# Final layer norm inside the experts' block, padding stores on two queues, last tile by halves of its rows

## The edit

In the second attention the stores of fixed padding rows (behind `sum` and behind `xs`) move from behind the last sequence to the front of SyncE's work, and the eight stores behind the experts' tokens are issued four by SyncE and four by ScalarE. In the last tile of the experts TensorE takes the down product of the first 128 rows whole, then that of the other 128. The block `finish` is gone: its loads, statistics, norm and stores stand at the end of the experts' block, the loads behind a wait for the last add, the norm in place in `o`. The inverse root is made by GpSimd with an addition and a power of -0.5, and the shift by a product and a negation; there is no Newton step.

```diff
+        def pad_regions(eng, experts):
+            eng.wait_ge(tail_ready, 1)
+            for e in experts:
+                row = eng.value_load(kept["tail_of"][0:1, e:e + 1], min_val=0, max_val=SPARE - TM)
+                eng.dma_start(hbm["xs"][bass.ds(row, TM)].rearrange("(t p) n -> p t n", p=P), kept["zeros"][:]
+                              ).then_inc(padded, 16)
...
             load_maxima(Step(0, 0, 0, 0, 0))
+            sp.wait_ge(zeros_set, 1)
+            zeros = kept["zeros"]
+            sp.dma_start(hbm["sum"][B * N:].rearrange("(t p) n -> p t n", p=P), zeros[:, :, 0:C]).then_inc(padded, 16)
+            sp.dma_start(hbm["xs"][SPARE:].rearrange("(t p) n -> p t n", p=P), zeros[:]).then_inc(padded, 16)
...
             store_x(last)
-            pad_regions()
+            pad_regions(sp, range(NE // 2))
+            sp.wait_ge(padded, (NE + 2) * 16)
...
             gates(last)
+            pad_regions(act, range(NE // 2, NE))
...
             steps(sp, load, total=NTILE, front=2, back=1)
+            sp.wait_ge(added, NTILE * TMT * 16)
+            for i in range(ROUNDS):
+                sp.dma_start(o[:, part(i)], rows("x2", i)).then_inc(o_loaded[i], 16)
+            for i in range(ROUNDS):
+                sp.wait_ge(out_ready, i + 1)
+                sp.dma_start(rows("out", i), o[:, part(i)]).then_inc(stored, 16)
+            sp.wait_ge(stored, ROUNDS * 16)
...
-                for g in range(MP):
-                    pe.wait_ge(h_split, st.s * MP + (g + 1))
-                    for m in range(g * MM, (g + 1) * MM):
-                        for t in range(TMT):
+                for half in (range(TMT),) if st.before(NTILE - 1) else ((t,) for t in range(TMT)):
+                    for g in range(MP):
+                        pe.wait_ge(h_split, st.s * MP + (g + 1))
+                        for m in range(g * MM, (g + 1) * MM):
+                            for t in half:
...
             steps(act, tile, total=NTILE, front=2, back=1)
+            for i in range(ROUNDS):
+                act.wait_ge(shift_ready, i + 1)
+                for t in range(GROUP * i, GROUP * i + GROUP):
+                    last = nc.scalar.activation(o[:, t], o[:, t], ACT.Identity, bias=shift[:, t:t + 1],
+                                                scale=rstd[:, t:t + 1])
+                last.then_inc(out_ready, 1)
...
             steps(dve, tile, total=NTILE, front=2, back=1)
+            chain = Chain(dve, dve_seq)
+            for i in range(ROUNDS):
+                dve.wait_ge(o_loaded[i], 16)
+                for t in range(GROUP * i, GROUP * i + GROUP):
+                    last = nc.vector.bn_stats(stats[:, t], o[:, t])
+                chain.link(last, apart=True)
+                for t in range(GROUP * i, GROUP * i + GROUP):
+                    last = nc.vector.bn_aggr(mv[:, t], stats[:, t])
+                last.then_inc(stats_ready, 1)
...
             pool.wait_ge(added, NTILE * TMT * 16)
+            chain.link(nc.gpsimd.memset(power[:], -0.5))
+            for i in range(ROUNDS):
+                pool.wait_ge(stats_ready, i + 1)
+                chain.link(nc.gpsimd.tensor_scalar(rstd[:, part(i)], mv[:, part(i), 1], EPS, None, ALU.add))
+                chain.link(nc.gpsimd.tensor_tensor(rstd[:, part(i)], rstd[:, part(i)], power[:], ALU.pow))
+                chain.link(nc.gpsimd.tensor_tensor(shift[:, part(i)], mv[:, part(i), 0], rstd[:, part(i)], ALU.mult))
+                nc.gpsimd.tensor_scalar(shift[:, part(i)], shift[:, part(i)], -1.0, None, ALU.mult).then_inc(shift_ready, 1)
...
         experts(nc, hbm, kept)
-        finish(nc, hbm)
```

More of the change, by code:

```diff
@@ L1085, in store_x @@
                              ).then_inc(x_stored[st.par], 16)
[L1087 to L1098, removed]
             def step(st):
@@ L1720, in experts, with part, rows @@
         gate_ready, added = sem("gate_ready"), sem("added")
-        pool_seq = sem("pool_seq")
+        pool_seq, dve_seq = sem("pool_seq"), sem("dve_seq")
+        o = sb("o", [P, NTOK, C])
+        stats = sb("stats", [P, NTOK, 6])
+        mv = sb("mv", [P, NTOK, 2])
+        rstd = sb("rstd", [P, NTOK])
+        shift = sb("shift", [P, NTOK])
+        power = sb("power", [P, GROUP])
+        o_loaded = [sem(f"o_loaded{i}") for i in range(ROUNDS)]
+        stats_ready, shift_ready, out_ready, stored = (sem(n) for n in ("stats_ready", "shift_ready", "out_ready", "stored"))
         block = ctx.enter_context(nc.Block())
         DM = FM // WDQ
+        def part(i):
+            return slice(i * GROUP, (i + 1) * GROUP)
+        def rows(name, i):
+            return hbm[name].rearrange("b t n -> (b t) n").rearrange("(p i) n -> p i n", p=P)[:, part(i)]
         def slots(name, row):
@@ L1788, in tile @@
                     pe.wait_ge(y_ready, st.s * TMT)
-                for g in range(MP):
-                    pe.wait_ge(h_split, st.s * MP + (g + 1))
-                    for m in range(g * MM, (g + 1) * MM):
-                        for t in range(TMT):
[L1793 to L1799, removed]
+                for half in (range(TMT),) if st.before(NTILE - 1) else ((t,) for t in range(TMT)):
[3 more added lines that the diff above has]
+                            for t in half:
+                                hi, lo = (a[:, m, t * P:(t + 1) * P] for a in (h_hi, h_lo))
+                                out = y_bank[t][:, 0:C]
+                                nc.tensor.matmul(out, hi, wd[:, st.par, m, 0], start=(m == 0), stop=False)
+                                nc.tensor.matmul(out, hi, wd[:, st.par, m, 1], start=False, stop=False)
+                                last = nc.tensor.matmul(out, lo, wd[:, st.par, m, 0], start=False, stop=(m == FM - 1))
+                                if m == FM - 1:
+                                    last.then_inc(y_filled, 1)
             steps(pe, tile, total=NTILE, front=2, back=1)
@@ L1940, in _ @@
             pool.wait_ge(added, NTILE * TMT * 16)
[L1943 to L1978, removed]
-            for i in range(ROUNDS):
[L1980 to L2039, removed]
```

## What the kernel has to compute

```python
x = _layernorm(x + _L0_attn_ref(x, Wqkv, Wproj, bproj))
x = _layernorm(x + _L0_xattn_ref(x, ctx_2048, w_qkv, w_proj, b_proj))
x = _layernorm(x + _L0_ffn_ref(x, router_w, router_b, gate_w, up_w, down_w))

# _L0_ffn_ref, for each expert e
w = jnp.sum(gates * (topi == e), axis=-1)
h = jax.nn.silu(x @ gw.T) * (x @ uw.T)
acc = acc + (h @ dw.T) * w[..., None]

# _layernorm, eps = 1e-5
return (x - m) / jnp.sqrt(v + eps)
```

## Where the time went without the edit

| | |
|---|---|
| median of 3 runs | 1655.88 us (1654.93 to 1657.29) |
| the profiled execution's own time | 1656.08 us |
| its span in the profile | 1654.3 us |
| TensorE busy in the span | 87% |
| VectorE, GpSimd, ScalarE busy | 66%, 56%, 50% |
| mean granted TensorE clock | 0.949 |

### One profiled run, no edit

The page is one execution under the profiler, slowest core; times in us unless marked ns, Lnnn a source line. Parts: engine busy times, 40 slices in busy tenths (PEclk is TensorE's granted clock), DMA queues, the critical chain, the costliest instruction groups (busy, mean ns, idle before and its releaser), DMA issues. The chain is left out here.

```text
span 1654.3 us, 39967 instructions
## 1 busy us (share of the span) xinstructions
PE 1447.1 (87%) x12956; PEld 1213.5 (73%) x12956; DVE 1086.5 (66%) x2511; ACT 830.5 (50%) x1599; POOL 929.5 (56%) x1170
## 2 busy tenths in 40 slices
PE   4599999999769898898896599999999999999990
PEld 3477777777635455555554499999999999999990
DVE  3376676766557688787874567576675666756754
ACT  2244444444415455565564356555565555655545
POOL 4234434444210233233233598989989989889980
PEclk8799999999959899999998799999999999999995
DMA  6255665665923645444541567667566575665545
GB/s 167 64 132 136 144 156 125 156 139 129 208 55 88 181 133 137 121 134 114 132 124 53 187 203 234 211 202 238 182 230 214 195 240 188 219 225 178 191 115 210
DMA packets 190409, 268.30 MB, mean 162 GB/s; under 512 B 36016, under 2 KB 164224, under 8 KB 175360
## 3 DMA queue, kind: packets, MB, share of 16 engines
q1 hardware_dynamic: 174192, 246.23, 50.0%
q0 software_dynamic: 14304, 18.75, 5.5%
q10 hardware_dynamic: 1840, 2.41, 0.6%
HBM read 188.70 MB, written 52.65 MB: 146 GB/s over the span
## 5 line engine op out<-in xcount | busy, mean ns | idle before, releaser
L1399 DVE TENSOR_REDUCE c_nm<-c_sm 128x1 f32<-128x333 f32 x512 | 237.0, 487 | 53.2 <-PE c_sm L1143 51.8
L1927 POOL TENSOR_TENSOR e_wd<-wd_raw,e_wd 128x512 fp32r<-128x512 f32 x156 | 243.6, 1562 | 12.7
L1872 DVE TENSOR_TENSOR e_h<-e_u,e_silu 128x512 f32<-128x512 f32 x156 | 106.3, 682 | 204.0 <-PE e_u L1782 203.8
L1852 DVE TENSOR_TENSOR gu_lo<-gu_raw,gu_hi 128x1024 fp32r<-128x1024 f32 x156 | 194.7, 1249 | 33.6 <-ACT gu_hi L1810 33.6
L1329 ACT ACTIVATE c_pm<-c_st 128x512 f32<-128x512 f32 x256 | 138.7, 593 | 128.5 <-PE c_st L1156 128.3
L1810 ACT CAST gu_hi<-gu_raw 128x1024 fp32r<-128x1024 f32 x156 | 163.3, 1048 | 77.3 <-PE e_u L1782 50.5
L1143 PE MATMUL c_sm<-ks,qs 96*128 96x333 bf16 x512 | 162.4, 329 | 27.2 <-DMA ks<-scratch_k 11.5
L1913 POOL DMA_INDIRECT scratch_sum<-e_y,e_home x78 | 156.9, 2011 | 41.2 <-issue 25.7
L1780 PE MATMUL e_g<-e_x_hi,gu_hi 128*128 128x256 f32 x624 | 175.3, 281 | 4.4 <-DVE e_h L1872 3.0
L1795 PE MATMUL e_y<-e_wd,e_h_hi 128*128 128x256 f32 x624 | 178.9, 287 | 0.0
L1797 PE MATMUL e_y<-e_wd,e_h_lo 128*128 128x256 f32 x624 | 176.4, 283 | 0.0
(11 more groups left out here) (208 smaller groups left out, 4087.3 us busy)
## 6 DMA issues: line engine op xcount, KB each, us to landing
gu_raw<-in_wg SPq DMA_DIRECT2D x39, 1024.0 KB, 6.8
gu_raw<-in_wu SPq DMA_DIRECT2D x39, 1024.0 KB, 9.4
wd_raw<-in_wd SPq DMA_DIRECT2D x39, 1024.0 KB, 4.7
qs<-b_own SPq DMA_DIRECT2D x192, 64.0 KB, 2.5
ks<-b_own SPq DMA_DIRECT2D x192, 64.0 KB, 2.8
e_xs<-scratch_xs SPq DMA_DIRECT2D x39, 260.0 KB, 8.2
ks<-scratch_k SPq DMA_DIRECT2D x32, 249.8 KB, 4.4
scratch_q<-b_planes SPq DMA_DIRECT2D x16, 384.0 KB, 2.9
```

Source lines behind the costliest of these rows:

```text
L1399: nc.vector.reduce_max(nm[:, st.par, n // TT, n % TT:n % TT + 1], sm_bank[n % sms][:, 0:NK], AX.X, negate=True).then_inc(sm_drained, 1)
L1852: nc.vector.tensor_tensor(gu_lo[:, :, :, cut], gu_raw[:, st.par, :, :, cut], gu_hi[:, :, :, cut], ALU.subtract).then_inc(gu_split, 1)
L1927: nc.gpsimd.tensor_tensor(wd[:, st.par, cut, 1], wd_raw[:, cut], wd[:, st.par, cut, 0], ALU.subtract).then_inc(wd_split, 1)
```

## Forecast, written ahead of the run

The prediction took serial chains at the seam and after the last matmul, with no engine full, as the bound; 3.0 + 8.0 = 11.0 us takes 1655.9 to 1645 us, between 1641 and 1650.5.

## Timing with the edit

New time over old: 0.9962, so close to no change.

The changed kernel took 1647.47 us, the kernel before 1655.03 us (medians of 22 runs each). The medians differ by 7.6 us; the ratio of the two kernels is put at 0.9962, with a 95% interval of 0.9945 to 0.9978, which is 6.3 us less (3.6 to 9.1). The profiled execution of the changed kernel took 1643.25 us, its span 1641.4 us. That is 12.9 us under the span of before, twice the difference of the runs, so the traces are compared stage by stage.

The account below looks back on a forecast made before the run.

Parts of the forecast that it names:

- 8.0 us in the final stage: After the last matmul: an earlier load and ScalarE setting the pace end activations at 1643.2 instead of 1651.20, saving 8.0 us.
- The load issued behind the add's own semaphore takes away 3.6 us: Final stage: the last add lands at 1619.54 but the load starts at 1623.17; issuing it behind the semaphore saves 3.6 us.
- ScalarE sets the pace, with 16.5 us for its 32 activations: Final stage: VectorE loses five refining operations, so ScalarE sets the pace; 32 activations take 16.2 us, 16.5 with waits.
- The power is allowed 0.5 us: Final stage, GpSimd's inverse root: an allowance of 0.5 us for the power, so ScalarE starts near 1626.7.
- The rival, a power of 2.2 us that makes GpSimd the pace: Final stage: eight GpSimd rounds of 3.0 us each, time about 1653 us; no chance of its own given.
- the padding stores set the seam: Between second attention and experts: four padding stores on each of two queues, scatter then last, seam 3.0 us shorter.
- the last tile by halves is worth nothing: Experts' last tile: no gain, since GpSimd's first add waited 3.06 us for the previous tile's add, not for rows.

## Afterwards

### Why the prediction was right on the end and wrong on the seam

The forecast was 1645 us, 11.0 us less, as 8.0 us in the final stage and 3.0 us at the seam between second attention and experts. The runs gave 6.3 us less (3.6 to 9.1), as one of the two terms came and the other didn't.

**The main cause of the gain: the last stage joined to the experts' block, with its inverse root made by GpSimd.** With that stage put back as a block of its own, its inverse root on ScalarE and VectorE again, and all else changed, the kernel took 1.0005 times the time before (0.9986 to 1.0024). By the traces the stretch from the last add to the end fell from 39.4 to 30.9 us, 8.5 us where 8.0 us were forecast. The shares of its parts, below, are read from one trace of each kernel; no run took them apart.

- *The load issued behind the add's own semaphore takes away 3.6 us.* It took away 4.5 us: 3.77 us from the last add's start to the load instead of 8.24. The forecast allowed 4.61 us, as it took a wait of 3.06 us ahead of an earlier add for the time in which the add before that one lands; the last add landed 3.7 us after its start. What had filled the gap was GpSimd's drain at the end of the experts' block, 3.98 us in the trace before.
- *ScalarE sets the pace, with 16.5 us for its 32 activations.* They ran without a gap in 16.27 us, where they had taken 19.88 us at the pace of VectorE's statistics and refinement, 2.64 us for each four.
- *The power is allowed 0.5 us.* It took 1.05 us, and the four operations on GpSimd about 2.0 us a round, as long as ScalarE's four activations (16.27 / 8 = 2.03 us). They just keep up. The rival, a power of 2.2 us that makes GpSimd the pace, did not come about, but by these numbers a power 0.1 us longer would have begun to show (an estimate). The longer power is most of the reason why ScalarE began 7.80 us behind the load and not 7.1, as forecast. That the sum still came near is in part luck: the load was 0.8 us earlier than forecast and ScalarE's start behind it 0.7 us later.

**The step that failed: that the padding stores set the seam, and four on each of two queues shorten it by 3.0 us.** In the traces the seam grew, from 15.66 to 17.03 us, and was 17.64 us in the kernel with the last stage put back. The stores were issued in 5 us instead of 10, but nobody was waiting for them. What ends last is GpSimd: when its last scatter has landed it drains for 5.29 us, and only then do the engines meet. Before, GpSimd was done 925.4 us into the execution and SyncE, with the padding, at 923.3. The forecast compared issue times and took the landing for the end of both chains; GpSimd's exit was missing in it. The trace before held the answer, in the instructions at the block's last line, which the list of busy engines leaves out. With GpSimd's wait for the scatters handed to SyncE, its drain began before they had landed and the seam fell to 14.20 us, which shows the drain as the setter. In the four traces in which GpSimd waits for its scatters, the seam is the landing time of the last scatter and 12.7 to 12.8 us on top: 2.9 us and 15.66, 3.9 and 16.68, 4.2 and 17.03, 4.9 and 17.64. The padding enters it only by way of that landing.

The loss of 1.4 us has its likeliest reason in crowding, which is argued and not shown: the same eight stores in half the time met GpSimd's scatters in flight. The median scatter landed 2.7 and 2.9 us after its issue in the two traces with the padding on one queue, and 4.4, 4.5 and 5.0 us in the three with two queues; the last scatter after 2.9 and 3.9 us, and after 4.2, 4.3 and 4.9 us. Back on one queue, with all else as changed, the seam was 16.68 us, which is 0.35 us less and not 1.4, because the last scatter of that execution was late all the same. How much of the loss is crowding and how much is one execution's scatter is open.

**A step not borne out: that the last tile by halves is worth nothing.** The halves were not taken back alone. In the changed trace GpSimd's first add of that tile waits 2.89 us for the previous tile's add and starts at 1608.67, as forecast, while the first half was ready at 1606.64. But the second half was ready only at 1609.44, the first rows of a tile taken whole are ready 0.4 us ahead of the last (half of the 0.84 us that ScalarE's scalings of both halves took before), and an add that waits for its rows starts 0.76 us behind them (ready at 1603.47, add at 1604.23, in the trace with the padding on one queue). So without the halves both adds would have come 1.1 to 1.5 us later, by an estimate from these numbers. In the traces with the padding on one queue and with the scatters awaited by SyncE both adds followed their own rows and not the previous tile's add. In the trace with the last stage put back the previous tile's add set the first one's start again, with both halves ready, and the halves won next to nothing. What they are worth on average is open.

**The sum.** 8.5 us at the end less 1.4 to 2.0 us at the seam is 6.5 to 7.1 us, near the 6.3 us of the runs. These are terms of single traces, and what the halves give lies in the stretch before, which differs by up to 8 us between executions, so the agreement is no proof of the sum. The forecast's 8.0 + 3.0 was right in its larger term and had the wrong sign in the smaller; the time still came out 2.5 us from the forecast 1645 us.

### What to carry to other kernels

Before a wait is moved off the seam between two blocks, look at the end of every engine there, drains and all: the engine that issued the last transfer need not be the one that lets go last. Work that only has to follow one transfer is better put behind that transfer's semaphore in the same block than behind a meeting of all engines; here that was 4.5 us by the traces. A second queue for stores nobody waits for earns nothing, and may hold up the transfers that somebody does wait for: beside the stores on two queues the last scatter landed after 4.2 to 4.9 us, beside one queue after 2.9 and 3.9 us.

### What the runs showed of the hardware

- GpSimd's drain on leaving a block with indirect DMAs took 5.29 us at the seam of four kernels, to the hundredth, and 3.98 us behind the experts before the change; SyncE's at the seam took 7 ns. Behind the first attention, where GpSimd issues no indirect DMA, it was 1.26 us, and 46 ns in the last block of the kernel before, where GpSimd has no work. The Trainium skill (VectorE: DVE Perf Modes, section "The DRAIN you can't avoid") tells of drains of about 12 ns on all five engines in a program's preamble and postamble. The drains here stand at the end of a block of code, another place: SyncE's is of that size, GpSimd's some 400 times as long. When GpSimd didn't wait for its scatters first, its drain ended 6.0 us after the last issue and 2.6 us after the last landing, so most of it ran beside the transfers. At the very end of the changed kernel it takes 4.29 us beside the last store and costs nothing.
- Eight stores of 260 KB from two queues were issued in 5 us instead of 10, and the median scatter beside them landed after 4.4 to 5.0 us instead of 2.7 to 2.9. The Trainium skill (DMA: Bandwidth & Descriptors, section "Issuing engines are not separate DMA queues") says that transfers started by different engines run on the same 16 DMA engines and that a second issuer saves only the sequencer's time. These traces agree: the issuing took half the time, and the seam ended no earlier.
- A power of 128x4 elements on GpSimd took 1.04 to 1.05 us, where an addition or a product of the same size took 0.20 to 0.25 us.
- One execution is a poor scale for 0.5%: the stretch between the experts' first load and the last add took 689.3, 690.3 and 690.8 us in three traces (the kernel before, the changed one, and that with the last stage put back) and 682.9 and 683.9 us in the two others. In the changed kernel's trace ScalarE waits 10.0 us for weights between 1520 and 1590 us, and in that with the padding on one queue not at all; what makes the weights late in some executions is open.
